# Local attention in a fused kernel: values of each token multiplied once per block, scores and attend in tiles of one head

**Trace summary.** One profiled execution on the slowest core, in us unless ns is written; L12 is line 12 of the kernel. 1 busy time (PEld: TensorE's weight loads), 2 busy tenths in 40 slices (PEclk: granted clock), 3 DMA queues, 4 the chain that ended last, 5 costly groups with the idle time before them and its releaser, 6 DMA issues.

```text
span 939.1 us, 11472 instructions; the slowest of 8 cores (933.4 to 939.1 us)
## 1 busy us (share of the span) xinstructions
PE 669.4 (71%) x4026; PEld 430.1 (46%) x4026; DVE 644.2 (69%) x1368; ACT 509.2 (54%) x879; POOL 294.6 (31%) x240
## 2 busy tenths in 40 slices
PE   5798989699500006427797645899989889998985
PEld 2454334343300003124454212577767767776774
DVE  2684547843488895986476394687787788888772
ACT  4376656212400005745595461567877877787783
POOL 0563001640300000002563041545544454554440
PEclk9699998799955557558799665899999999999996
DMA  6364000000000000000000301200203020030000
GB/s 180 115 241 155 0 0 1 0 1 0 1 27 15 9 6 0 0 1 1 1 1 2 113 1 34 80 1 12 103 1 114 2 90 24 1 114 1 1 1 6
DMA packets 7961, 34.18 MB, mean 36 GB/s; under 512 B 2920, under 2 KB 4320, under 8 KB 5728
## 3 DMA queue, kind: packets, MB, share of 16 engines
q1 hardware_dynamic: 6928, 32.49, 10.1%
q10 hardware_dynamic: 976, 0.96, 0.4%
HBM read 32.01 MB, written 0.13 MB: 34 GB/s over the span
## 4 chain that ended last, share of the span: by engine, by line
PE 50%; DVE 25%; ACT 11%; issue 8%; POOL 4%; DMA 1%; POOLq 0%; DVEq 0%; ACTq 0%; SPq 0%
PE ps L1618 5%; PE ps L354 4%; PE ps L245 4%; PE ps L1660 4%; PE ps L1684 4%; PE ps L1638 3%; DVE big L979 3%; POOL big L2036 3%; PE ps L361 3%; PE ps L248 3%; PE ps L1694 2%; PE ps L1653 2%; DVE squares L975 2%; PE ps L677 1%; PE ps L558 1%
## 5 line engine op out<-in xcount | busy, mean ns | idle before, releaser
L2036 POOL TENSOR_TENSOR big<-scratch 64x512 f32<-64x512 f32 x24 | 55.5, 2312 | 79.1 <-DVE scratch L2119 79.0
L466 POOL TENSOR_TENSOR scratch<-scratch,small 128x1024 f32<-128x1024 f32 x32 | 60.8, 1902 | 47.4 <-DVE small L521 47.4
L887 PE MATMUL ps<-small,constants 32*128 32x16 f32 x2 | 0.6, 378 | 94.5 <-DVE squares L1016 94.5
L2278 POOL TENSOR_SCALAR x<-x,small 128x512 f32<-128x512 f32 x4 | 6.2, 1564 | 194.3 <-DVE small L2324 194.3
L266 DVE TENSOR_TENSOR xn<-ps,scratch 128x512 f32<-128x512 f32 (+1 forms) x33 | 22.0, 681 | 54.8 <-ACT scratch L261 54.6
L255 ACT ACTIVATE scratch<-ps 128x512 f32<-128x512 f32 (+1 forms) x34 | 19.8, 583 | 73.3 <-PE ps L245 73.3
L1684 PE MATMUL ps<-scratch,constants 128*128 128x512 f32 x96 | 50.4, 607 | 5.6 <-ACT log_variance L1869 5.6
L1653 PE MATMUL ps<-big 128*96 128x512 f32 x96 | 50.6, 609 | 3.5 <-ACT big L1890 3.5
L1660 PE MATMUL ps<-big 96*128 96x128 f32 x384 | 51.9, 279 | 1.4 <-ACT big L1850 1.4
L1660 PEld LDWEIGHTS ps<-big 96*128 96x128 f32 x384 | 48.3, 194 | 8.2 <-issue 5.6
L2009 POOL TENSOR_TENSOR scratch<-big 128x512 f32<-128x512 f32 x24 | 30.6, 1275 | 68.0 <-issue 44.8
(11 more groups left out here) (360 smaller groups left out, 1922.7 us busy)
## 6 DMA issues: line engine op xcount, KB each, us to landing
big<-local_attn SPq DMA_DIRECT2D x6, 2050.0 KB, 9.1
big<-fside SPq DMA_DIRECT2D x8, 1024.0 KB, 7.1
big<-local_ffn SPq DMA_DIRECT2D x6, 537.5 KB, 3.6
weights<-weights_d SPq DMA_DIRECT2D x1, 2164.0 KB, 13.1
constants<-constants_d SPq DMA_DIRECT2D x1, 1296.5 KB, 11.8
x<-x_t SPq DMA_DIRECT2D x1, 1024.0 KB, 7.8
weights<-weights_d SPq DMA_DIRECT2D x1, 968.0 KB, 8.9
weights<-weights_d SPq DMA_DIRECT2D x1, 516.5 KB, 9.0
```

The source lines that it names most:

```text
L466: nc.gpsimd.tensor_tensor(by_head(prob[j % 3]), by_head(prob[j % 3]), per_head(mx[j % 2]), ALU.subtract)\
L2036: return eng.tensor_tensor(dst, by_window(tq), by_window(rq), ALU.mult)
```

**Starting point.**

| | us |
|---|---|
| median of 3 runs | 941.7 (939.68 to 942.16) |
| the profiled execution, its own time | 940.95 |
| span of its slowest core | 939.1 (the others 933.4 to 937.2) |
| busy in that span: PE / DVE / ACT / POOL | 669.4 / 644.2 / 509.2 / 294.6 |

**Task.**

```python
def local_attention(q, k, v):
    b, h, n, d = q.shape
    w = WINDOW                      # 32
    nw = n // w
    bq = q.reshape(b, h, nw, w, d)
    ...
    def look(t):
        p = jnp.pad(t, ((0, 0), (0, 0), (1, 0), (0, 0), (0, 0)))
        return jnp.concatenate([p[:, :, :nw], p[:, :, 1:]], axis=3)
    bk2, bv2 = (look(bk), look(bv))
    ...
    mask = (it < jb) | (it > jb + w) | (jb == -1)
    sim = jnp.einsum('bhwie,bhwje->bhwij', bq, bk2) * QK_SCALE
    sim = jnp.where(mask, -jnp.finfo(sim.dtype).max, sim)
    attn = jax.nn.softmax(sim, -1)
    out = jnp.einsum('bhwij,bhwje->bhwie', attn, bv2)
    return out.reshape(b, h, n, d)
...
for i in range(DEPTH):              # 6
    x = attn_layer(shift_tokens(x), Wqkv[i], q_scale[i], k_scale[i], Wo[i]) + x
    x = ffn_layer(shift_tokens(x), ln_g[i], ln_b[i], W1[i], b1[i], W2[i], b2[i]) + x
```

**Patch.** Queries are rotated into one plain tile by GpSimd alone; each head's scores are a 64x64 weight tile against 96 keys, and each head's attend a 96x64 weight tile against 64 probabilities, so a score or attend product becomes two. Values of the block's 128 tokens are multiplied once and copied to SBUF once; two or three DMAs per step, issued by SyncE, lay out the two groups' overlapping 96 tokens. ScalarE copies each half's attend output in one instruction over 128 partitions instead of two over 64, and issues the loads of the later layers' weights, which SyncE issued before.

```diff
-    pos = f // (2 * WIN) * WIN + f % WIN
+    pos = f % GQ
...
-        q_bd = [take(NW * 2 * WIN) for _ in range(2)]
+        q_rot = [take(CH) for _ in range(2)]
...
-        v_win = [take(BG * PH * P) for _ in range(2)]
+        v_first = [take(CH) for _ in range(LSTEPS)]
+        v_second = [xn[:, (2 + i) * CH:(3 + i) * CH] for i in range(2)]
+        v_own = [y[:, (1 + i) * CH:(2 + i) * CH] for i in range(2)]
...
-                ins = nc.tensor.matmul(bank(5)[:, g * GK:(g + 1) * GK], q_bd[k % 2][:, at:at + P],
-                                       k_rot[:, quad * PH + b * 2 + g // BG, first:first + GK], start=False,
-                                       stop=(g == NG - 1), skip_group_check=True)
+                for e in range(2):
+                    rows = slice(e * DH, (e + 1) * DH)
+                    ins = nc.tensor.matmul(bank(5)[rows, g * GK:(g + 1) * GK], q_rot[k % 2][rows, at:at + GQ],
+                                           k_rot[rows, quad * PH + b * 2 + g // BG, first:first + GK], start=False,
+                                           stop=(g == NG - 1), skip_group_check=True)
...
-                ins = nc.tensor.matmul(bank(O_BANKS[b])[:, g * P:(g + 1) * P], v_win[k % 2][0:GK, v_at:v_at + P],
-                                       p_t[0:GK, at:at + P], start=True, stop=True)
+                v_at = (2 * b + g // BG) * P
+                for e in range(2):
+                    ins = nc.tensor.matmul(bank(O_BANKS[b])[e * DH:(e + 1) * DH, g * GQ:(g + 1) * GQ],
+                                           window_of(k, g % BG)[:, v_at + e * DH:v_at + (e + 1) * DH],
+                                           p_t[0:GK, at + e * GQ:at + (e + 1) * GQ], start=True, stop=True)
...
-            values_pe(k, 0).then_inc(sem("lo_v1p"), 1)
-
-        def values_second_pe(pe, k):
-            pe.wait_ge(*need("lo_v1", k + 1))
-            values_pe(k, 1).then_inc(sem("lo_v2p"), 1)
+                pe.wait_ge(*need("lo_v", k))
+            nc.tensor.matmul(bank(3), xs[l % 2][:, WIN + blk * BT:WIN + (blk + 1) * BT], LA(l, "wv")[:, quad * CH:(quad + 1) * CH],
+                             start=True, stop=True).then_inc(sem("lo_vp"), 1)
...
         def attend_pe(pe, m, b):
             pe.wait_ge(*need("lo_pts", 2 * m - 1 + b))
+            if b == 0:
+                pe.wait_ge(*need("lo_vw%d" % ((m - 1) % 2), window_copies(m - 1)))
...
-            for e in range(2):
-                src = ps[e * 64:e * 64 + 64, O_BANKS[b], :].rearrange("p (w e q) -> p w e q", e=2, q=WIN)[:, :, e, :]
-                dst = o_sb[e * 64:e * 64 + 64, b * S:(b + 1) * S].rearrange("p (w q) -> p w q", q=WIN)
-                nc.scalar.activation(dst, src, ACT.Copy).then_inc(sem(name), 1)
+            nc.scalar.activation(o_sb[:, b * S:(b + 1) * S], bank(O_BANKS[b])[:, 0:S], ACT.Copy).then_inc(sem(name), 1)
...
+                if e % 2 == 1 and after < DEPTH:
+                    act.dma_start(la_w[after % 2], la_d[after]).then_inc(sem("lo_w%d" % (after % 2)), 16)
...
-            rotated_query(nc.gpsimd, 1, k).then_inc(sem("lo_qbd1"), 1)
+            nc.gpsimd.tensor_tensor(q_rot[k % 2], tq, rq, ALU.mult).then_inc(sem("lo_qbd1"), 1)
...
-                dve.wait_ge(*need("lo_qa", n))
-                dve.wait_ge(*need("lo_rq", n))
-                rotated_query(nc.vector, 0, k).then_inc(sem("lo_qbd"), 1)
...
+        def windows_sp(sp, k):
+
+            own = v_own[k % 2]
+            sp.wait_ge(*need("lo_v", k + 1))
+            if k > 1:
+                sp.wait_ge(*need("lo_o2", k - 1))
+            sp.dma_start(v_first[k % LSTEPS][WIN:GK, :], own[0:GQ, :]).then_inc(sem("lo_vw%d" % (k % 2)), 16)
+            sp.dma_start(v_second[k % 2][0:GK, :], own[WIN:P, :]).then_inc(sem("lo_vw%d" % (k % 2)), 16)
+            if place_of(k)[1] == 0:
+                sp.dma_start(v_first[(k + 2) % LSTEPS][0:WIN, :], own[P - WIN:P, :]).then_inc(sem("lo_vw%d" % (k % 2)), 16)
```

More of the change, by code:

```diff
@@ L167, in build @@
             "lo_qu": ("f1_q2T_saved", NC), "lo_rec": ("f1_q2", NC), "lo_rk": ("f1_down", NC), "lo_rq": ("f1_y", NC),
-            "lo_s": ("f1_yT", NC), "lo_sum": ("f1_up", NC * NT), "lo_v1": ("f1_ms2", NC * NT),
+            "lo_s": ("f1_yT", NC), "lo_sum": ("f1_up", NC * NT), "lo_v": ("f1_ms2", NC * NT),
             "g3_scores": ("ff0_up", NC * FJ), "g3_centred": ("ff0_h", NC * FJ), "g3_exp": ("ff0_down", NC), "g3_p": ("ff0_y", NC),
@@ L173, in build @@
             "lo_qa": ("mo_y", NC), "lo_qsw": ("mo_su", (NC - EARLY) * (EPAIR + 1)),
-            "lf_h": ("f1_h", NC * NT), "lo_ku": ("f1_total", 2), "lo_wo": ("f1_weights", 2), "lo_v2": ("f1_abs", 2), "lo_qbd": ("f1_max", NC),
+            "lf_h": ("f1_h", NC * NT), "lo_ku": ("f1_total", 2), "lo_wo": ("f1_weights", 2), "lo_vw0": ("f1_abs", 2),
             "lf_up": ("dt_root", 2), "lf_g": ("dt_on", 4),
-            "lo_v1p": ("dt_row", 4 * (S // 64 + 15)), "lo_v2p": ("dt_min", 4 * (S // 64 + 15)), "lo_ksw": ("dt_path", 16),
+            "lo_vp": ("dt_row", 4 * (S // 64 + 15)), "lo_vw1": ("dt_min", 4 * (S // 64 + 15)), "lo_ksw": ("dt_path", 16),
             "lo_lnk": ("dt_handed", S // 64 + 14), "lo_pts": ("dt_lrow", 8), "lo_qbd1": ("dt_log", 2), "lo_sqk": ("dt_dist", 2),
@@ L1635, in scores_pe @@
             for g in range(NG):
-                at = (b * NG + g) * P
+                at = (b * NG + g) * GQ
                 first = blk * BT + g % BG * GQ
-                ins = nc.tensor.matmul(bank(5)[:, g * GK:(g + 1) * GK], q_bd[k % 2][:, at:at + P],
-                                       k_rot[:, quad * PH + b * 2 + g // BG, first:first + GK], start=False,
-                                       stop=(g == NG - 1), skip_group_check=True)
+                for e in range(2):
[3 more added lines that the diff above has]
+                                           stop=(g == NG - 1), skip_group_check=True)
             ins.then_inc(sem("lo_s"), 1)
@@ L1647, in probs_pe, with window_of, window_copies @@
             ins.then_inc(sem("lo_pt"), 1)
[L1649 to L1654, removed]
+        def window_of(k, g):
+            return (v_first[k % LSTEPS] if g == 0 else v_second[k % 2])[0:GK, :]
+        def window_copies(k):
+            return 16 * sum(3 if place_of(i)[1] == 0 else 2 for i in range(k % 2, k + 1, 2))
         def attend(k, b):
@@ L1658, in attend @@
                 at = (b * NG + g) * P
-                v_at = g % BG * CH + (2 * b + g // BG) * P
-                ins = nc.tensor.matmul(bank(O_BANKS[b])[:, g * P:(g + 1) * P], v_win[k % 2][0:GK, v_at:v_at + P],
-                                       p_t[0:GK, at:at + P], start=True, stop=True)
+                v_at = (2 * b + g // BG) * P
[3 more added lines that the diff above has]
+                                           p_t[0:GK, at + e * GQ:at + (e + 1) * GQ], start=True, stop=True)
             return ins
@@ L1688, in output_pe @@
             l, blk, quad = place_of(k)
-            pe.wait_ge(*need("lo_o2s", 2 * (k + 1)))
+            pe.wait_ge(*need("lo_o2s", k + 1))
             if quad == 0 and k > 1:
@@ L1702, in local_turn_pe, with values_pe @@
                 second_turn_pe(pe, k)
-        def values_first_pe(pe, k):
+        def values_pe(pe, k):
+            l, blk, quad = place_of(k)
             if k > 0:
-                pe.wait_ge(*need("lo_v2", k))
-            values_pe(k, 0).then_inc(sem("lo_v1p"), 1)
-        def values_second_pe(pe, k):
-            pe.wait_ge(*need("lo_v1", k + 1))
-            values_pe(k, 1).then_inc(sem("lo_v2p"), 1)
+                pe.wait_ge(*need("lo_v", k))
+            nc.tensor.matmul(bank(3), xs[l % 2][:, WIN + blk * BT:WIN + (blk + 1) * BT], LA(l, "wv")[:, quad * CH:(quad + 1) * CH],
+                             start=True, stop=True).then_inc(sem("lo_vp"), 1)
         def rest_of_scores_pe(pe, k):
@@ L1718, in first_scores_pe @@
         def first_scores_pe(pe, k):
-            pe.wait_ge(*need("lo_qbd", k + 1))
             pe.wait_ge(*need("lo_qbd1", k + 1))
@@ L1729, in turned_pe @@
             if m > 1:
-                pe.wait_ge(*need("lo_o2s", 2 * (m - 1)))
+                pe.wait_ge(*need("lo_o2s", m - 1))
             probs_pe(b)
@@ L1745, in first_turn_pe @@
                 key_pe(pe, k)
-                values_first_pe(pe, k)
+                values_pe(pe, k)
             if k > 1:
@@ L1754, in first_turn_pe @@
                 norms_pe(pe, n, "lo_sqk", "lo_lnq", n, sqk, "lo_nk")
-                values_second_pe(pe, k)
             if back:
@@ L1792, in second_turn_pe @@
                 turned_pe(pe, m, 0)
-            if front:
-                values_second_pe(pe, k)
             if e is not None:
@@ L1877, in rootq_act @@
             if n > 1:
-                act.wait_ge(*need("lo_qbd", n - 1))
                 act.wait_ge(*need("lo_qbd1", n - 1))
@@ L1886, in rootk_act, with values_act @@
             nc.scalar.activation(rk, lnk[:], ACT.Exp, bias=C("lnback"), scale=-0.5).then_inc(sem("lo_rk"), 1)
[L1888 to L1891, removed]
```

(30 more changed lines are left out.)

**Forecast.** TensorE was taken to bound the local layers; 941.7 - 21 (value products) - 3 (rotation wait), with small tiles at about nothing, gave about 918 us. Range: 902 to 937 us, 8 times in 10.

**Outcome.** The edit saved 2.1% of the run time.

| | before | after |
|---|---|---|
| median | 941.55 us (10 runs) | 920.0 us (10 runs) |
| span of the slowest core in the profiled execution | 939.1 us | 917.6 us |
| busy PE / DVE / ACT / POOL | 669.4 / 644.2 / 509.2 / 294.6 us | 643.5 / 629.8 / 473.0 / 273.9 us |

The ratio is 0.9786, with a 95% interval of 0.976 to 0.9811: the change is faster, by 21.5 us between the medians. The ratio leaves out one run before, of 955.66 us, in which the chip was in a slower state.

The account below looks back on a forecast made before the run.

Parts of the forecast that it names:

- The values: Local layers' value product on TensorE: half of it, from a line busy 50.6 us, goes; 21 to 25 us saved.
- all of the removed product is in TensorE's own order: Value product: none of the removed half lies behind another engine's wait, so 21 to 25 us come off the time.
- The small tiles: Score and attend products, each split in two on a quarter or half of the array: about nothing either way.
- twice the records at half the cost: Score and attend products, today 384 records each at about 130 ns: more but cheaper records, about nothing either way.
- half the weight load or overlap in rows and columns: Score and attend tiles: 64 columns load in half the time of 128, and neighbouring tiles in other rows or columns overlap.
- The rotation: GpSimd's query rotation ahead of the score bands: 2312 ns on 64 strided partitions shrinks on 128 plain ones; 3 us counted.
- Other waits come in behind it: Ahead of the score bands: other waits replace the rotation's, so only 3 us of TensorE's 13.7 us idle time counted.
- The DMAs and weight loads: Value windows are needed about a step after their copy, so their DMAs should be hidden, as should weight loads.
- The way to be slower: Small tiles at 80 ns, 123 us against 102, plus 0.4 us a step more rotation wait: about 951 us; slower 0.11.
- The sum, 918 us: Whole kernel: 941.7 less 21 for the value product and 3 for the query rotation, about 918 us.

**Why the prediction was right in its time and wrong in its terms.**

The main cause, outright: three parts of the change save time, the rotation in one engine and the values most, the small tiles less, and the rotation also protects the other two. The layers repeat in pairs of steps, and ten full pairs show 18.5 of the 21.5 us: they took 275.3 us before and 256.8 after. Kernels with a part of the change divide this up. In each, a filler stood in the second step of the pair to keep TensorE's clock up, a value product issued again that nobody reads. With the values part alone the ten pairs took 267.9 us, 7.4 less; with the small tiles and the single output copies too 265.3 us, another 2.6; with the rotation in one engine too 256.9 us, another 8.4; and without the filler 256.8. These are the slowest cores of the profiled executions; the others agree within 0.3 us, but for one core of the kernel after (259.7). In whole times the values are worth 7.8 us (933.87 against 941.66 us), tiles and copies 6.3 us (927.53), of which some is no gain of the tiles, as told below, and the rotation about 8.5 us (0.9851 to 0.9761 in ratio to the kernel before). Without the rotation in one engine, and without the filler, the values part alone took 943.0 us, no gain, and values and tiles together 958.2 us, slower than the kernel before.

- **The values, predicted at 21 us.** The step that failed is the sentence that all of the removed product is in TensorE's own order. Half of it was not on the path: in the second step of each pair TensorE waits for the rotation ahead of the score band, the matmul with which a step's scores begin, and the wait took the saving in. A second value product put back into the first steps alone cost 7.9 us in the ten pairs and 10.7 us between medians; put back into the second steps alone it cost 0.25 us. The mistake was to price a product by its line's busy time over all steps, when the same line stands in two steps that different engines bound.

- **The small tiles, predicted at nothing either way.** The size was off: with the single copies they gave 2.6 us in the ten pairs. The price taken, twice the records at half the cost, came out near for the scores and too high for the attend; which of the two reasons given carries it, half the weight load or overlap in rows and columns, these runs don't separate. The chain of waits has, behind one band, in the kernel before:

```profile
802.29 0.86 PE ps L1638 x8
803.15 0.70 PE ps L1817 x6
803.85 0.89 PE ps L1660 x8
```

and in the kernel after:

```profile
790.84 0.81 PE ps L1642 x16
791.65 0.86 PE ps L1820 x6
792.51 0.62 PE ps L1666 x16
```

  Sixteen small score records take 0.81 us for eight large ones in 0.86, and the attend 0.62 us for 0.89. Part of it is given back between them: the feed-forward's six records, unchanged, take 0.86 us instead of 0.70 behind a group of small tiles. The Trainium skill, page "TensorEngine Tiling (Array Packing)", section "Tiling Modes", says that changing the tiling mode drains TensorE; the trace agrees with a cost of that kind, 0.16 us here. Of the 6.3 us between the whole times, the slowest cores of the two traces show 2.6 us in the ten full pairs (267.9 us with large tiles, 265.3 with small ones), 1.7 us in the last, shorter pair (1.3 us on other cores), and another 1.7 us behind it. Behind it no score, attend or output copy runs: TensorE's granted clock was 0.50 there with the large tiles and 0.75 with the small ones, and the last six records of the feed-forward took 1.62 against 0.91 us. In the kernel after it was 0.58 and they took 1.62 us too, so these 1.7 us are mostly the clock and no gain of the tiles. Why the clock differed there is open.

- **The rotation, predicted at 3 us for a shorter instruction.** That it would be shorter was right (2312 to 1457 ns), the reason was wrong: it was not the strided layout on 64 partitions. With the plain layout and the work shared by two engines, it took 2.37 us as before. What stretched it was VectorE's own two multiplications beside it: it ended 1.13 us behind the second of them in the strided layout and in the plain one, and 1.12 us behind the one that is left on 128 partitions. The band comes 0.77 us earlier in each pair, 8.5 us in the eleven pairs that have this wait, as much as the runs give. "Other waits come in behind it" did not come true: the stretch that ends in this wait became shorter by 0.77 us, the difference of the two rotations there (2.37 and 1.64 us, 0.73) and a little more. That the wait's total went up, from 13.7 to 16.6 us, is no contradiction, since TensorE has less to do ahead of it.

- **The DMAs and weight loads, predicted as hidden.** They are. In 30 us of the kernel after, the copies of the value windows land in 2.2 to 2.6 us, and program order has the attend read them about a step later:

```profile
big<-local_attn ACTq DMA_DIRECT2D x1, 2050.0 KB, 9.5
xn<-y SPq DMA_DIRECT2D x2, 192.0 KB, 2.6
big<-y SPq DMA_DIRECT2D x2, 128.0 KB, 2.3
big<-y SPq DMA_DIRECT2D x1, 64.0 KB, 2.2
```

  and none of TensorE's waits between 629 and 905 us ends on a DMA. The two that sum to most, with their total in us, their number and the longest:

```profile
PE ps L1636 <- POOL big L2020: 15.3, 11, 1.4
PE ps L1787 <- DVE y L2088: 4.7, 11, 0.4
```

- **The way to be slower, predicted at 951 us** by a floor for small tiles. It was not there. The danger was another and close: with values and tiles, but the rotation still shared, the kernel took 958.2 us, because behind most of its waits of 2.16 us for the rotation TensorE ran at a granted clock near half. One product more per pair in that wait, and it took 927.53 us.

The sum, 918 us, came within 2 us of the 920.0 measured: the values were priced at 21 us instead of about 8, and the tiles and the rotation at 3 us together instead of 11 in the ten pairs and 15 in whole times. Errors in opposite directions covered each other; that the time came out was luck.

**What to carry to other kernels.**

Price a removed instruction step by step, by the wait that ends last in that step, not by its line's total: the same product of 0.86 us was worth 0.79 us in one step and nothing in the next. Where an engine's instruction is long, look at what its neighbour runs at the same time before blaming its shape. And before taking work from TensorE ahead of a wait, see how long the wait becomes: a longer one can cost more at a lower clock behind it than the removed work was worth, and a useless product in it can pay.

**What the hardware showed that was not expected.**

TensorE's granted clock fell in the middle of dense work, behind single waits of 2.02 and 2.16 us, and was 0.50 to 0.65 for 4 to 10 us; behind the waits of 1.06 to 1.39 us at the same place it held at 1.00, with one exception seen: on one of the eight cores of the kernel after it fell to 0.59 and then 0.52 behind one wait of 1.39 us, and that pair took 28.7 us where the others took 25.6 to 25.8. It did not fall behind every one of the long waits (two pairs of 26.7 us stand among pairs of 29 to 31 us on one core), and cores differed: in the profiled execution with the shared rotation their spans ran from 934.5 to 956.4 us at mean clocks from 0.835 to 0.817. What decides it in a single case these runs don't settle. The Trainium skill, page "TensorE: Matmul & The Clock Gate", Part 1, describes a gate with the two levels 1.2 and 2.4 GHz, the higher of which the array's own activity releases; these rows agree, with 1.00 behind the band where a product more filled the wait and 0.65, then 0.56, where none did.
